# Two-pass attention: the mask added by half-array matmuls, and the rows of the maximum sent by DMA

## The diff under test

The maxima of a chunk are no longer turned by TensorE and copied by ScalarE. VectorE transposes them in blocks of 32 (N), and the SyncE queue sends them by four DMAs to DRAM and by two more into the q stack, behind the q and k rows, which now end at row 48. T uses the 48 rows alone, so that nothing has to be cleared, and the constant rows of the k stack are set by DMA. S of a chunk starts 10 instead of 6 slots after its last T. The mask is added by four matmuls that use half of the array's rows each. TensorE no longer waits for GpSimd's clearing at the start of a layer. Loads of the next head pair are issued from the same queue, between the rows of two chunks.

```diff
 EPS = 1e-5
 MASKED = -1e30
 PARTS = 2
-STACK = [(0, 0, 0), (HS, 1, 0), (2 * HS + PARTS, 0, 1)]
-TOP_ROW = 2 * HS
+STACK = [(0, 0, 0), (HS, 1, 0), (2 * HS, 0, 1)]
+TOP_ROW = 3 * HS
...
 UNITS = HP * PAIR_UNITS
 BANKS = 3
 RING = 6
-AHEAD = 6
+AHEAD = 10
+QUAD = 32
 E0, I0, CAP, TOPK = 64, 128, 128, 8
...
-                pool.wait_ge(const_made, 3)
-                nc.gpsimd.tensor_copy(e.ident_h[:, :], e.ident[:, :]).then_inc(const_made, 1)
-                nc.gpsimd.tensor_copy(e.ident_b[:, :], e.ident[:, :]).then_inc(const_made, 1)
+                for w in range(2):
+                    for half, ident, later in ((0, e.half_ident[:, w, :], e.half_later[:, w, :]), (1, upper[:, 0, w, :], upper[:, 1, w, :])):
+                        first = (w - half) * HALF
+                        nc.gpsimd.affine_select(out=ident, in_=ident, compare_op=ALU.not_equal, fill=1.0,
+                                                base=first, pattern=[[-1, P]], channel_multiplier=1).then_inc(const_made, 1)
+                        nc.gpsimd.affine_select(out=later, in_=later, compare_op=ALU.is_ge, fill=MASKED,
...
         if t < UNITS:
             unit("T", t)
             if t == ends[chunk[t]]:
-                due += [(clock + 1, "B", chunk[t]), (clock + 2, "C", chunk[t]), (clock + 4, "N", chunk[t])]
+                due += [(clock + 1 + n, kind, chunk[t]) for n, kind in enumerate("BCDN")]
                 known[chunk[t]] = clock + AHEAD
             t += 1
...
         masked = sb("masked", [P, 2, 2, CH])
         block_max = sb("block_max", [P, 2, TPC, 2, NC])
         row_max = sb("row_max", [P, TPC, 2])
-        neg_part = sb("neg_part", [P, TPC, 2, PARTS], F16)
+        neg_part = sb("neg_part", [P, TPC, QUAD], F16)
+        tops = sb("tops", [1, CH], F16)
...
+                def neg_rows(c):
+
+                    i, j, u, t = units[ends[c]]
+                    sp.wait_ge(neg_turned_ready, c + 1)
+                    past(sp, neg_rows_set[c % 2], c // 2 * NEG_ROWS)
+                    for r in range(2 * PARTS):
+                        sp.dma_start(e.neg_rows[c % 2, r].rearrange("(t a r) -> a t r", t=TPC, a=P // QUAD), neg_turned[r:P:QUAD, c % 2, :, :]).then_inc(neg_stored, 16)
+                    sp.wait_ge(neg_stored, (c + 1) * 2 * PARTS * 16)
+                    for h in range(2):
+                        rows = slice(h * HALF + TOP_ROW, h * HALF + TOP_ROW + PARTS)
+                        sp.dma_start(q_stack[i % 2][rows, j * CH:(j + 1) * CH], e.neg_rows[c % 2, h * PARTS:(h + 1) * PARTS]).then_inc(neg_rows_set[c % 2], 16)
+
                 load(0)
+                sp.wait_ge(tops_made, 1)
+                for p in range(2):
+                    for h in range(2):
+                        for part in range(PARTS):
+                            row = h * HALF + TOP_ROW + part
+                            sp.dma_start(k_stack[p][row:row + 1, :].rearrange("o (c r) -> o c r", r=CH),
+                                         tops[0:1, :].rearrange("p (o r) -> p o r", o=1).to_broadcast([1, NC, CH])).then_inc(tops_set, 16)
                 load(1)
                 if l == 1:
...
-                for i in range(2, HP):
-
-                    sp.wait_ge(scores_ready, (i - 1) * PAIR_UNITS)
-                    load(i)
+                for c in range(HP * NC):
+                    neg_rows(c)
+                    if c % NC == 1 and 1 < c // NC + 1 < HP:
+
+                        sp.wait_ge(scores_ready, (c // NC) * PAIR_UNITS)
...
             def _(pool):
-                def clear_tops(p):
-                    for h in range(2):
-                        row = h * HALF + TOP_ROW
-                        nc.gpsimd.memset(q_stack[p][row:row + PARTS, :], 0.0).then_inc(zeros_set, 1)
-
...
                 stage(1)
                 for i in range(2, HP):
 
-                    pool.wait_ge(scores_ready, (i - 1) * PAIR_UNITS)
+                    pool.wait_ge(pv_done, (i - 1) * PAIR_UNITS)
                     pool.wait_ge(v_staged, i)
-                    clear_tops(i % 2)
-
-                    pool.wait_ge(zeros_set, 2 * (i + 1))
-                    pool.wait_ge(pv_done, (i - 1) * PAIR_UNITS)
                     stage(i)
...
-                        pe.wait_ge(zeros_set, 4 if i < 2 else 2 * (i + 1))
                     slot_free(pe, "T", m)
                     width = P * (t + 1) if u == j else CH
                     for h in range(2):
-                        rows = slice(h * HALF, h * HALF + SR)
+                        rows = slice(h * HALF, h * HALF + TOP_ROW)
                         last = nc.tensor.matmul(ring[:, place["T", m], h, 0:width], q_stack[p][rows, j * CH + t * P:j * CH + (t + 1) * P],
                                                 k_stack[p][rows, u * CH:u * CH + width], start=True, stop=True)
...
                     slot_free(pe, "S", m)
+                    if m == 0:
+                        pe.wait_ge(tops_set, 8 * 16)
                     if m == 0 or chunk[m] != chunk[m - 1]:
 
-                        pe.wait_ge(neg_rows_set, 2 * chunk[m] + 2)
+                        pe.wait_ge(neg_rows_set[chunk[m] % 2], (chunk[m] // 2 + 1) * NEG_ROWS)
                     c0 = P * t if u == j else 0
                     for h in range(2):
                         rows = slice(h * HALF, h * HALF + SR)
                         last = nc.tensor.matmul(ring[:, place["S", m], h, c0:CH], k_stack[p][rows, u * CH + t * P:u * CH + (t + 1) * P],
                                                 q_stack[p][rows, j * CH + c0:(j + 1) * CH], start=True, stop=u < j)
                     if u == j:
-                        for h in range(2):
-                            last = nc.tensor.matmul(ring[:, place["S", m], h, c0:c0 + P], e.ident_b[:, :], e.later[:, :], start=False, stop=True)
+                        for w in range(2):
+                            for h in range(2):
+                                rows = slice(h * HALF, (h + 1) * HALF)
+                                last = nc.tensor.matmul(ring[:, place["S", m], h, c0:c0 + (w + 1) * HALF], e.half_ident[rows, w, :],
+                                                        e.half_later[rows, w, 0:(w + 1) * HALF], start=False, stop=w == 1)
                     last.then_inc(scores_ready, 1)
 
...
-                def neg_rows(n, c):
-
-                    pe.wait_ge(neg_ready, c + 1)
-                    past(pe, neg_rows_set, 2 * c)
-                    past(pe, out_taken, count_before(n, "O"))
-                    for t in range(TPC):
-                        for h in range(2):
-                            row = h * HALF + TOP_ROW
-                            last = nc.tensor.matmul(aux[row:row + PARTS, t * P:(t + 1) * P], neg_part[:, t, h, :], e.ident_h[:, :],
-                                                    start=True, stop=True)
-                    last.then_inc(neg_rows_ready, 1)
...
-                def neg_rows_out(c):
-                    i, j, u, t = units[ends[c]]
-                    act.wait_ge(neg_rows_ready, c + 1)
-                    for h in range(2):
-                        rows = slice(h * HALF + TOP_ROW, h * HALF + TOP_ROW + PARTS)
-                        nc.scalar.activation(q_stack[i % 2][rows, j * CH:(j + 1) * CH], aux[rows, :], ACT.Copy).then_inc(neg_rows_set, 1)
-
...
                 def row_tops(c):
                     i, j, u, t = units[ends[c]]
                     dve.wait_ge(top_taken, ends[c] + 1)
-                    nc.vector.tensor_reduce(row_max[:, :, :], block_max[:, c % 2, :, :, 0:j + 1], AX.X, ALU.max).then_inc(chain, 1)
+                    past(dve, second_neg, c)
+                    nc.vector.tensor_reduce(row_max[:, :, :], block_max[:, c % 2, :, :, 0:j + 1], AX.X, ALU.max).then_inc(tops_known, 1)
 
                 def negate(c):
-                    dve.wait_ge(chain, 2 * c + 1)
-                    past(dve, neg_rows_ready, c)
-                    nc.vector.tensor_scalar(neg_part[:, :, :, 0], row_max[:, :, :], -1.0 / TOP, None, ALU.mult).then_inc(chain, 1)
-                    dve.wait_ge(chain, 2 * c + 2)
-                    nc.vector.scalar_tensor_tensor(neg_part[:, :, :, 1], row_max[:, :, :], -1.0 / TOP, neg_part[:, :, :, 0],
-                                                   ALU.mult, ALU.subtract).then_inc(neg_ready, 1)
+                    dve.wait_ge(tops_known, c + 1)
+                    past(dve, neg_turned_ready, c)
+                    nc.vector.tensor_scalar(neg_of[:, :, :, 0], row_max[:, :, :], -1.0 / TOP, None, ALU.mult).then_inc(first_neg, 1)
+
+                def negate_rest(c):
+                    dve.wait_ge(first_neg, c + 1)
+                    nc.vector.scalar_tensor_tensor(neg_of[:, :, :, 1], row_max[:, :, :], -1.0 / TOP, neg_of[:, :, :, 0],
+                                                   ALU.mult, ALU.subtract).then_inc(second_neg, 1)
+
+                def turn_neg(c):
+                    dve.wait_ge(second_neg, c + 1)
+                    if c >= 2:
+
```

(90 more changed lines are left out.)

## The program it belongs to

```python
qkv = encodings @ attn_W + attn_b
q, k, v = jnp.split(qkv, 3, axis=-1)          # 16 heads of 16
scores = jnp.einsum('bhki,bhqi->bhkq', k, q) / math.sqrt(HS)
mask = jnp.arange(n)[:, None] <= jnp.arange(n)[None, :]
scores = jnp.where(mask, scores, jnp.float32(NEG_INF))
prob = jax.nn.softmax(scores, axis=2)
combined = jnp.einsum('bhkq,bhkl->bhql', prob, v)
```

## The kernel as it stood

| | before |
|---|---|
| median of 3 runs | 4867.06 us (4864.73 to 4871.22) |
| the profiled execution's own time | 4856.96 us |
| span in the profile | 4855.2 us |
| TensorE matmul busy (PE) | 3971.0 us, 82% |
| VectorE busy (DVE) | 3275.9 us, 67% |
| ScalarE busy (ACT) | 2686.7 us, 55% |
| GpSimd busy (POOL) | 593.7 us, 12% |
| mean granted TensorE clock | 0.891 |

### Profiler output for the unedited kernel

One profiled execution on the slowest core, in us unless ns is written; L12 is line 12 of the kernel. 1 busy time (PEld: TensorE's weight loads), 2 busy tenths in 40 slices (PEclk: granted clock), 3 DMA queues, 4 the chain that ended last, 5 costly groups with the idle time before them and its releaser, 6 DMA issues. The chain is left out here.

```text
span 4855.2 us, 86408 instructions
## 1 busy us (share of the span) xinstructions
PE 3971.0 (82%) x33337; PEld 1646.2 (34%) x33338; DVE 3275.9 (67%) x6028; ACT 2686.7 (55%) x3336; POOL 593.7 (12%) x534
## 2 busy tenths in 40 slices
PE   6599999999998987885648699999999998733991
PEld 4223233233232345453324132323323332232661
DVE  3588898898888813652114888888889888651224
ACT  2277777777786832101114478777787786611220
POOL 0200000000000002005641100000000000134005
PEclk8799999999999965886768799999999999956995
DMA  2301011011010000105653101101101100041223
GB/s 101 67 1 14 1 15 14 2 14 15 1 14 1 1 1 27 45 18 135 144 125 89 47 2 14 15 2 14 15 1 15 14 2 1 1 152 58 63 65 112
DMA packets 133487, 174.59 MB, mean 36 GB/s; under 512 B 19651, under 2 KB 120181, under 8 KB 129810
## 3 DMA queue, kind: packets, MB, share of 16 engines
q1 hardware_dynamic: 114706, 137.30, 11.1%
q0 software_dynamic: 18432, 32.42, 3.2%
HBM read 106.65 MB, written 66.19 MB: 36 GB/s over the span
## 5 line engine op out<-in xcount | busy, mean ns | idle before, releaser
L729 ACT ACTIVATE prob_a<-ring_a 128x1024 f32<-128x1024 f32 (+3 forms) x2304 | 2159.7, 952 | 606.9 <-PE ring_a L659 331.8
L759 DVE TENSOR_REDUCE block_max_a<-ring_a 128x2 f32<-128x1024 f32 x1792 | 2133.1, 1221 | 254.8 <-PE ring_a L644 233.0
L683 PE MATMUL acc_a<-prob_a,v_head_a 128*32 128x256 f32 x17920 | 1408.1, 381 | 15.4 <-ACT acc_sb_a L741 15.2
L644 PE MATMUL ring_a<-k_stack_a,q_stack_a 50*128 50x512 f16 (+3 forms) x4608 | 873.6, 377 | 265.9 <-ACT prob_a L729 134.1
L659 PE MATMUL ring_a<-q_stack_a,k_stack_a 50*128 50x512 f16 (+3 forms) x4608 | 855.5, 371 | 8.5 <-DVE block_max_a L759 3.1
L764 DVE CUSTOM_DVE_ANT_0 masked_a<-ring_a,mask 128x128 f32<-128x128 f32 (+3 forms) x1024 | 458.6, 487 | 176.6 <-PE ring_a L644 175.6
L683 PEld LDWEIGHTS acc_a<-prob_a,v_head_a 128*32 128x32 f32 x17920 | 374.1, 108 | 568.7 <-issue 515.5
L659 PEld LDWEIGHTS ring_a<-q_stack_a,k_stack_a 50*128 50x128 f16 x4608 | 218.8, 93 | 833.4 <-issue 450.6
L644 PEld LDWEIGHTS ring_a<-k_stack_a,q_stack_a 50*128 50x128 f16 x4608 | 222.7, 93 | 679.5 <-ACT prob_a L729 401.6
L602 POOL MEMSET q_stack_a<- 2x4096 f16 x32 | 112.1, 3504 | 2238.9 <-PE ring_a L663 2237.9
L736 ACT ACTIVATE q_stack_a<-aux_a 2x512 f16<-2x512 f32 x256 | 150.9, 590 | 199.8 <-PE aux_a L695 193.4
(11 more groups left out here) (251 smaller groups left out, 3202.0 us busy)
## 6 DMA issues: line engine op xcount, KB each, us to landing
re_wu<-in_L_up SPq DMA_DIRECT2D x64, 256.0 KB, 2.8
q_stack_a<-q_parts SPq DMA_DIRECT2D x96, 128.0 KB, 6.9
k_stack_a<-k_parts SPq DMA_DIRECT2D x96, 128.0 KB, 7.2
queue<-fn_nil SPq DMA_DIRECT2D x9, 1024.0 KB, 10.8
fe_x_in<-queue SPq DMA_DIRECT2D x72, 128.0 KB, 2.0
results<-fe_y_sb SPq DMA_DIRECT2D x72, 128.0 KB, 1.7
q_parts<-part SPq DMA_DIRECT2D x32, 256.0 KB, 2.1
k_parts<-part SPq DMA_DIRECT2D x32, 256.0 KB, 2.1
```

The costliest lines, as they stand in the source:

```text
L644: last = nc.tensor.matmul(ring[:, place["T", m], h, 0:width], q_stack[p][rows, j * CH + t * P:j * CH + (t + 1) * P], k_stack[p][rows, u * ...
L683: last = nc.tensor.matmul(acc[rows, tiles[0] * P:2 * P], v_head[:, i % 2, h, u * TPC + t, :], weights, start=first, stop=final, skip_group ...
L729: nc.scalar.activation(prob[:, m % RING, :, c0:CH], ring[:, place["S", m], :, c0:CH], ACT.Exp, scale=1.0 / SCORE).then_inc(exp_done, 1)
L759: nc.vector.tensor_reduce(best, ring[:, place["T", m], :, :], AX.X, ALU.max).then_inc(top_taken, 1)
```

## Forecast, written ahead of the run

The prediction took the matmul engine to set the pace in both attention layers. Its terms, 100 + 45 + 15 + 36 - 24 = 172 us gained, gave 4695 us, expected between 4630 and 4780.

## Measured

New time over old: 0.9506, so faster.

The changed kernel takes 4624.99 us (median of 4 runs, 4623.16 to 4630.69), beside 4865.9 us for the kernel before in the same comparison: ratio 0.9506, 95% interval 0.9489 to 0.9522, 241 us less. The time lies just under the low end of the range, and the gain is 241 us where 172 were forecast.

What follows compares the result with a forecast made beforehand.

Steps and rivals of the forecast that it cites:

- The copies stall the ring of three score buffers: Both attentions, first pass: removing ScalarE's copies of the maxima ends TensorE's waits for exponentials, worth 121 us, counted as 100.
- the small matmuls add to it: Both attentions: removing the eight small matmuls per chunk that fed the copies saves TensorE 61 us, counted as 45.
- The mask gains 15 us: Diagonal units: the new mask streams a quarter fewer columns but loads twice as many weights; 15 us gained of 146.
- The start of a layer gains 36 us: Start of each attention: TensorE starts near 185 instead of 202.69 us, not awaiting GpSimd's clearing; 18 us a layer.
- The later second pass and the DMA of the maxima cost 9 + 15 us: Second pass four slots later per layer, 9 us; two DRAM hops felt at head pairs' first chunks and tails, 15 us.
- The strongest way to the other side: Two DRAM hops outlast their slots; TensorE's queue stalls about 3 us per chunk, 384 us, giving 5080; slower overall: 0.05.
- the deductions: Costs subtracted in the forecast sum: 9 us for the later second pass and 15 for the maxima's DRAM hops, together 24.

## Looking back

### Why the prediction was right in its direction and too small in its size

The main cause of the 241 us is what the old way of turning a chunk's maxima into rows did to the score buffers: eight small matmuls on TensorE, then two copies on ScalarE in the middle of the exponentials that free these buffers. Put back as spare work with its old waits, this chain costs the changed kernel 130 us (4755.07 against 4624.99). The second cause is the mask, 75 us (4700.48 with the full-array mask put back, and 64 us gained by the half-array mask alone in the old kernel). The third is the earlier start of both attentions, 30 us by the waits in the traces; no run tests it alone. Together that is 235 of 241. Starting the second pass ten units behind the first instead of six gained 18 us when changed alone in the old kernel (4848.55 against 4866.15). With it the parts come to 253; whether they overlap or their errors add up is not shown.

Point by point:

- **The copies stall the ring of three score buffers and the small matmuls add to it: 100 + 45 us predicted, 130 measured.** Right in the main. The waits of TensorE for exponentials fell from 134.1 to 25.1 us, and came back to 129.6 with the chain. The division was wrong, though, and that the sum comes near is in part luck. As spare work the matmuls alone cost 15 us (4639.99), the copies alone 57 (4681.68) and both, without the waits between the engines, 62 (4687.18). So about half of the chain's price comes from the waits. In one chunk of the trace ScalarE stops in front of the copies for 0.17 us until the matmuls are done and then works 1.2 us while a finished score waits. Without that wait, it seems, ScalarE does a part of the copies where it has some slack; this is argued from the two runs, not seen by itself.
- **The mask gains 15 us: it measured 64 to 75.** This is the step that failed. On the 512 diagonal units, where a triangle of the scores is masked, four matmuls on half of the array's rows each replace two on all of them. The prediction took the mask's busy time, 146 us in these units, and counted a quarter fewer columns against twice the weight loads. Made as wide as before, the half-array mask costs only some 12 us more (4637.21), so the columns are the small part. The large part is when the matmuls can start. From S, the second pass's score matmuls, to T, the next ones of the first pass, a diagonal unit of full width takes 0.54 us with the full array, 0.34 with halves at the same columns and 0.31 in the changed kernel. The first weights of the half mask load while S still streams, and the two heads' matmuls go side by side as S's and T's do. The busy time shows little of it: it fell from 0.29 to 0.25 us a unit, 19 us in all. The rows that tell the old mask's price were in the old trace: there S to T took 0.54 us on that diagonal unit (starts at 840.83 and 841.37) and 0.23 on a plain one (846.23 and 846.46).
- **The start of a layer gains 36 us: 30 measured.** Right in its mechanism, by the traces. Waits for GpSimd at the two starts were 64.2 us; waits for the loads in their place are 34.6. TensorE started at 187.56 us instead of the 185 that were assumed.
- **The later second pass and the DMA of the maxima cost 9 + 15 us: almost nothing measured.** These deductions were too large, the smaller miss. The two hops through DRAM take 5.0 us at the first chunk, and TensorE waited for them 4.4 us in the whole kernel. Four units more between the passes did not cost 9 us in the old kernel when changed alone, but gained 18. The waits for exponentials in that run are as much fewer (116.2 instead of 134.1); why is not shown.
- **The strongest way to the other side, a stall of 3 us at every chunk, did not come:** the five-microsecond trip fits into the six slots (one unit of each pass, about 1.2 us) that are left for it.

Had the mask stood in the sum with 75 and the deductions with 5, it would have read 100 + 45 + 75 + 36 - 5 = 251, 10 us above what was measured. What stays open is how much of the full-array mask's cost is the late weight loads and how much the change between full and half array: no run separates them.

### What to carry to other kernels

Price a small matmul by the starts of its neighbours, with it and without it, and not by its busy time: between matmuls that use half of the array's rows each, two full-array matmuls here took 0.23 us a unit more than four half-array ones, where the busy times differ by 0.04. A short copy on an engine with a fifth of its time idle can still set the pace when it waits for another engine in the middle of a ring of buffers; look at the wait first: here the bare work cost 62 us, the same work with its waits 130. A slow way through DRAM is free where the order of the work leaves it enough slots: here a trip of 5 us in each of 128 chunks was waited for 4.4 us in all.

### What the runs showed of the hardware

Weight loads for 64 rows began 0.01 us after the start of a matmul on those same rows (1132.12 after 1132.11), two loads of 96 ns behind one pair of matmuls. Loads for all 128 rows, behind the same kind of pair, began 0.31 us after its start (1158.43 after 1158.12). ScalarE copies of 2x512 took 612 ns each from SBUF and 590 from PSUM; an activation of 128x512 took 598 in the changed kernel, so two partitions were no cheaper than 128. Four DMAs of 1 KB each from SBUF to DRAM and two back, with a wait between, took 5.0 us from the first issue to the matmul that used the rows, at the first chunk.
